# Embedding ahead of the query-row or values step in three slots, one output tile a slot later, one copy behind the next relu

### Which function is being tuned?

```python
# 1. embedding: 16x16 patches (768 numbers) to 192, then layernorm
y = einsum('nsi,oi->nso', patches, W) + b
h = (y - mu) / sqrt(var + 1e-5) * ln_w + ln_b
# 2. attention, 12 heads of 16, quantised; no softmax
q, k, v = split(layernorm(h) @ Wqkv.T)           # each fake_quant to -4..3
attn = fake_quant(q*scale @ k.T / N, s_attn, 0, 7)
h = h + fake_quant(attn @ v, s_after, -4, 3) @ Wproj.T + bproj
# 3. experts: one of 8 chosen per token, hidden width 64
route_prob = softmax((xt @ enc_w + enc_b) @ sw_w + sw_b)
hid = gelu(xt @ w1 + b1) * onehot
h = h + (hid @ w2 + onehot @ b2) * max(route_prob)
```

### What does the change do?

In slots 1, 7 and 13 TensorE now issues all of the slot's embedding products ahead of the slot's steps (before: one of them, then the steps, then the rest). In slots 2, 8, 14 and 20 all come behind the steps, as before. In groups of 6 tiles the output product (`down`) of the third tile is issued in slot 13 instead of 12. In groups that embed 6 tiles, ScalarE copies the second tile's embedding out in slot 5 instead of 4, which is behind the relu of slot 5. The table `HEADS_EVAC` had no reader.

```diff
-EVAC1_6 = [1, 4, 7, 10, 13, 16]
+EVAC1_6 = [1, 5, 7, 10, 13, 16]
...
 AV = [8, 14, 20, 26]
-HEADS_EVAC = AV
+EMBED_LAST = [k % SLOTS for k in AV]
+EMBED_FIRST = [AV[-1] - SLOTS - 1, AV[0] - 1, AV[1] - 1]
...
-DOWN_6 = [10, 11, 12, 18, 19, 23]
+DOWN_6 = [10, 11, 13, 18, 19, 23]
...
                     work = embeds_of(one, s) if one else []
-                    ahead = 0 if any((k - s) % SLOTS == 0 for k in AV) else 1
+                    ahead = 0 if s in EMBED_LAST else len(work) if s in EMBED_FIRST else 1
                     for tile, j in work[:ahead]:
                         embed(tile, j)
```

### What did one profiled run look like?

One profiled execution on the slowest core, in us unless ns is written; L12 is line 12 of the kernel. 1 busy time (PEld: TensorE's weight loads), 2 busy tenths in 40 slices (PEclk: granted clock), 3 DMA queues, 4 the chain that ended last, 5 costly groups with the idle time before them and its releaser, 6 DMA issues.

```text
span 982.2 us, 24907 instructions
## 1 busy us (share of the span) xinstructions
PE 906.1 (92%) x8196; PEld 780.7 (79%) x8196; DVE 740.9 (75%) x2853; ACT 678.2 (69%) x1420; POOL 542.3 (55%) x988
## 2 busy tenths in 40 slices
PE   7677999999999999999889899999999999998877
PEld 5565888888888888888778788888888888887766
DVE  4667878788878878778676778878788877878653
ACT  2367877777787777777666677777786877777731
POOL 4535564747566564746537366564746566564342
PEclk9997999999999999999999999999999999999979
DMA  8221121211112120212112021121211111000000
GB/s 242 97 81 34 50 61 46 61 46 58 50 50 69 37 78 30 78 32 69 48 37 66 30 65 54 46 69 40 68 46 58 45 54 52 8 13 14 13 13 29
DMA packets 32835, 52.53 MB, mean 53 GB/s; under 512 B 4812, under 2 KB 19644, under 8 KB 32708
## 3 DMA queue, kind: packets, MB, share of 16 engines
q1 hardware_dynamic: 30880, 49.78, 16.6%
q10 hardware_dynamic: 1828, 1.16, 0.4%
HBM read 41.30 MB, written 9.63 MB: 52 GB/s over the span
## 4 chain that ended last, share of the span: by engine, by line
PE 76%; ACT 6%; issue 5%; DVE 5%; POOL 0%; DVEq 0%; ACTq 0%
PE near_ps L665 18%; PE mixed_ps L804 13%; PE mixed_ps L794 13%; PE mixed_ps L647 12%; PE scores_ps L725 5%; PE near_ps L740 3%; PE turn_ps L680 3%; ACT relu L922 3%; PE turn_ps L681 2%; PE mixed_ps L758 1%; PE mixed_ps L759 1%; PE mixed_ps L802 1%; PE mixed_ps L770 1%; PE mixed_ps L769 1%; ACT y L890 1%
## 5 line engine op out<-in xcount | busy, mean ns | idle before, releaser
L922 ACT ACTIVATE relu<-scores_ps,c_prob 98x784 uint16<-98x784 f32 x384 | 348.9, 910 | 143.7 <-PE scores_ps L725 118.3
L665 PE MATMUL near_ps<-we,x_sb 128*128 128x192 f32 x1176 | 255.2, 337 | 6.4 <-ACT y L890 2.8
L1007 POOL TENSOR_TENSOR ve<-mv,const_sb 128x1 f32<-128x1 f32 x294 | 61.8, 210 | 291.1 <-DVE mv L1361 285.9
L665 PEld LDWEIGHTS near_ps<-we,x_sb 128*128 128x128 f32 x1176 | 191.8, 193 | 14.5 <-issue 5.2
L1010 POOL TENSOR_TENSOR rs<-ve,const_sb 128x1 f32<-128x1 f32 x294 | 174.9, 595 | 23.1
L1027 POOL TENSOR_TENSOR expd<-econst,below 128x8 f32<-128x8 f32 x98 | 164.0, 1675 | 39.5 <-DVE below L1291 39.5
L1202 DVE TENSOR_SCALAR prob<-relu 98x784 bf16<-98x784 uint16 x384 | 149.1, 388 | 9.2 <-ACT relu L922 0.8
L804 PE MATMUL mixed_ps<-w_sb,hid 128*128 128x192 f32 x784 | 145.9, 330 | 0.0
L804 PEld LDWEIGHTS mixed_ps<-w_sb,hid 128*128 128x128 f32 x784 | 125.4, 191 | 1.3
L1177 DVE TENSOR_SCALAR xn<-h,mv,rs 128x192 f32<-128x192 f32 x196 | 73.6, 376 | 35.7 <-POOL rs L1010 35.4
L957 ACT ACTIVATE hid<-mixed_ps,b_sb 128x384 f32<-128x384 f32 (+1 forms) x128 | 73.0, 586 | 38.6 <-PE mixed_ps L794 37.6
(11 more groups left out here) (157 smaller groups left out, 2195.7 us busy)
## 6 DMA issues: line engine op xcount, KB each, us to landing
x_sb<-in_x SPq DMA_DIRECT2D x97, 384.0 KB, 3.0
out<-out_sb SPq DMA_DIRECT2D x98, 96.0 KB, 1.6
we<-in_tok_w SPq DMA_DIRECT2D x6, 96.0 KB, 3.3
x_sb<-in_x SPq DMA_DIRECT2D x6, 64.0 KB, 3.8
w_sb<-in_w SPq DMA_DIRECT2D x1, 384.0 KB
hid<-in_w_qkv ACTq DMA_DIRECT2D x1, 288.0 KB, 6.4
hid<-in_w_qkv ACTq DMA_DIRECT2D x2, 144.0 KB, 8.5
hid<-in_w SPq DMA_DIRECT2D x1, 256.0 KB
```

What stands on the lines that cost most here:

```text
L665: pe.matmul(dst, x_sb[:, tile % X_RING, j], we[:, j], start=j == 0, stop=False)
L922: act.activation(relu16[:, u % 2], scores_ps[0:KEYS, 2 * (u % VISIT):2 * (u % VISIT) + 2, 0:2 * SEQ], ACT.Relu, scale=c_prob[0:KEYS, :]).t ...
```

### What were the times without the change?

| | before |
|---|---|
| median of 3 runs, us | 982.57 (981.69 to 982.58) |
| the profiled execution: its time / its span, us | 983.97 / 982.2 |
| granted TensorE clock, mean | 0.982 |
| TensorE matmul (PE) busy | 906.1 us, 92% |
| VectorE (DVE) busy | 740.9 us, 75% |
| ScalarE (ACT) busy | 678.2 us, 69% |
| GpSimd (POOL) busy | 542.3 us, 55% |
| chain of waits | PE 76%, ACT 6%, issue 5%, DVE 5% |

### Did it help?

Run time went up by 2.6%.

| | before | after |
|---|---|---|
| median, us | 982.13 (981.61 to 982.58, 4 runs) | 1007.67 (1006.39 to 1008.97, 4 runs) |
| ratio to before | | 1.0258, 95% interval 1.0242 to 1.0273 |
| profiled execution: time / span, us | 983.97 / 982.2 | 1008.97 / 1007.2 |
| granted TensorE clock, mean | 0.982 | 0.966 |
| TensorE busy / not busy, us | 906.1 / 76.1 | 919.5 / 87.7 |

The changed kernel is slower by 25.5 us, more than twice the 11.5 us that were forecast (14.5 lost, 3 gained). The span grew by 25.0 us in two nearly equal parts: TensorE is idle 11.6 us longer, and busy 13.4 us longer with the same 8196 matmuls.

A forecast was written before the change was run, and what follows sets the result against it. The prediction took TensorE to bound the kernel (busy 92% of the span, 76% of the chain of waits). It summed 982.6 + 14.5 lost - 3 gained = 994 us, with a range of 985 to 999.

The forecast's parts named there:

- The wait in front of the product with the values: Next slot's values product, after embedding and step share a slot: y and product 0.5 us later, 29 times, 14.5 us lost.
- The price of idle time: Gaps before the product with the values: little absorption expected, 14.5 us of waiting counted, no term for a changed clock.
- The relu that no longer waits for the embedding: Before slot 6's scores, 14 passes: at most 6.3 us; most moves to f_c, so 0.2 us a pass, about 3 gained.
- The output product one slot later: Output product moved by one slot: same TensorE work, still between the same scores, counted as nothing.
- The way to a faster kernel: Embedding's bank freed in time: 29 gaps (6.3 us) vanish, relu's 6.3 us come fully, 970 us; chance of faster 0.09.

### Why was the prediction wrong in size and right in direction?

**Main cause.** The measured loss of 25.5 us has one cause: in slots 1 and 7 TensorE finishes the embedding early, but ScalarE, which works strictly in its own order, still copies the step's result ahead of the embedding. The product with the values of the next slot therefore waits 0.68 us instead of 0.20 us for that copy in 28 of 29 places: 19.6 us in all instead of 6.3. With ScalarE told to copy the embedding first, and nothing else changed in the new kernel, the kernel took 981.36 us beside 982.91 of the kernel before, so the whole loss hangs on that order. With TensorE's new order alone, without the two table entries, the loss was there in full (1010.82 us). About half of it is waiting. About 11 us, or a little under half, is a lower granted clock that comes with the longer waits: it went when TensorE was given something to do in them.

**The wait in front of the product with the values: right.** The prediction read from ScalarE's stream that the copy of the embedding would start 0.5 us later and the product with it, 29 times, 14.5 us. Measured were 0.48 us in 28 places, 13.3 us, and with the gaps filled by useless matmuls, which themselves cost about 2 us, the kernel was slower than before by 13.9 us.

**The price of idle time: the step that failed.** The prediction summed waits only, at an unchanged clock. That is a term of about 11 us put at nothing, the largest part of the 14 us by which the forecast fell short. In the changed kernel the mean granted clock fell from 0.982 to 0.966 and the same matmuls were busy 13.4 us longer. Single passes show it: 55.75 us before, 56.58 after where the clock stayed full, 58.00 where it fell once to its half level for some 3.5 us. That the gaps cause such falls was shown by filling them: five small matmuls in a gap of 0.7 us, whose result nobody reads, left the delay in place and took the time from 1007.7 to 996.8 us, with the clock at 1.00 from 120 to 880 us. Not all 13.4 us are theirs: in the profiled execution 6.1 us arose before the first product with the values, where no gap had grown, and 7.4 us in 13 passes of the steady part behind it. With TensorE's new order alone that first product came as early as before, and these passes were busy 10.5 us longer. What makes the clock at the start differ from one profiled execution to the next is open. The Trainium skill describes the kind in "TensorE: Matmul & The Clock Gate", section "A second HAM failure mode: psum-queue depth-cycling": short idle times between groups of matmuls can make the clock go up and down. The trace agrees: between 120 and 880 us the clock was low in six places, and five of them began 2.5 to 2.7 us behind the start of a product with the values that had waited 0.68 or 0.69 us.

**The relu that no longer waits for the embedding: the mechanism was right, the gain could not be told from none.** The prediction took 0.2 us a pass, 3 us. TensorE's waits for relu did shrink by 6.2 us, but the next expert product waits for VectorE's f_c, and that wait grew by 6.3 us. With only the two table entries changed the ratio was 0.9989, with an interval of 0.9977 to 1.0001, so the gain was 2.3 us at most. The prediction saw the f_c wait of 0.21 us right behind, but let it take too little. This is an error of at most 3 us.

**The output product one slot later: counted as nothing.** It was tried only together with ScalarE's later copy, and the pair made no difference that can be told from none.

**The way to a faster kernel** that the prediction named, 970 us with the 29 gaps and the relu's waits gone, did not come even with ScalarE's order mended (981.36 us). That kernel waited for y at one of these places (0.5 us) and still needed 55.76 us a pass against 55.75. TensorE waited elsewhere instead: from 120 to 880 us for y, relu, f_c and ScalarE's copy in front of the next embedding 17.2 us together, against 18.1 us before.

### What carries over to other kernels?

Reordering one engine's work can cost time when the engine that empties its buffers keeps its old order: read the consumer's stream line by line and ask what stands in front of the copy that you wait for. Price new idle time of a busy TensorE twice, once as waiting and once as the clock that it may lose; here the second was nearly as large as the first. When a wait is to be removed, look at the wait right behind it, which can take most of the gain. And when two profiles are compared, take the same stretch of work from both: a difference at the start of an execution need not come from the change.

### What did the runs show of the hardware?

Gaps of 0.69 us in front of the product with the values, in a TensorE that is busy for 54 of 56 us a pass, were enough to bring the granted clock down; gaps of 0.20 us at the same places were not. It did not fall in every pass: the pass that began at 170.63 us had the same gaps and kept the full clock, the one at 283.78 did not. Where it fell it tended to fall again, as in four passes in a row at 286, 344, 402 and 460 us. These falls and the one at 761 us came behind the gap in slot 2; none between 120 and 880 us came behind the equally long gap in slot 8, so the length of the gap alone doesn't decide. One fall cost about 1.4 us of busy time (a pass of 58.00 us against 56.58). Five useless bf16 matmuls in each such gap, 0.59 us by the profile and 150 in all, made a pass 0.16 us longer and the kernel 11 us faster. What decides between a pass with a fall and one without was not tried.
